# Expert look-ups, split last logits and counts on TensorE between the blocks and the expert tiles

**Trace summary.** The page is one execution under the profiler, slowest core; times in us unless marked ns, Lnnn a source line. Parts: engine busy times, 40 slices in busy tenths (PEclk is TensorE's granted clock), DMA queues, the critical chain, the costliest instruction groups (busy, mean ns, idle before and its releaser), DMA issues.

```text
span 207.8 us, 3816 instructions
## 1 busy us (share of the span) xinstructions
PE 171.1 (82%) x824; PEld 121.1 (58%) x825; DVE 164.4 (79%) x606; ACT 113.1 (54%) x294; POOL 139.9 (67%) x144
## 2 busy tenths in 40 slices
PE   0329698899898989531698899999999999999991
PEld 0215265757666638421365577777777777777770
DVE  2789899999999676794898998878787878795641
ACT  4689679998997770450143344444444444444430
POOL 1287889999999922004777777777777777654335
PEclk9999999879996969655589999999999999999999
DMA  6588356395989976580344333323333234211010
GB/s 161 186 303 303 114 192 198 123 371 172 341 288 268 304 201 205 152 267 26 104 106 115 120 93 114 103 88 105 95 100 103 84 88 104 110 46 53 34 57 0
DMA packets 20732, 31.16 MB, mean 150 GB/s; under 512 B 2559, under 2 KB 14343, under 8 KB 20713
## 3 DMA queue, kind: packets, MB, share of 16 engines
q1 hardware_dynamic: 16520, 21.24, 32.2%
q0 software_dynamic: 3744, 9.47, 15.1%
q10 hardware_dynamic: 448, 0.23, 0.4%
HBM read 22.41 MB, written 9.44 MB: 153 GB/s over the span
## 4 chain that ended last, share of the span: by engine, by line
PE 59%; DVE 24%; issue 6%; ACT 4%; DMA 3%; POOL 1%; SPq 1%; DVEq 0%; POOLq 0%; ACTq 0%
PE bank L818 20%; PE bank L838 14%; PE bank L715 5%; DVE sv L922 4%; PE bank L716 4%; PE bank L794 4%; PE bank L829 4%; DVE sk L922 3%; DVE six L902 3%; PE bank L727 3%; PE bank L685 3%; ACT shared L558 2%; DMA shared<-x 2%; DVE six L1078 1%; PE bank L705 1%
## 5 line engine op out<-in xcount | busy, mean ns | idle before, releaser
L465 POOL DMA_INDIRECT shared<-x_rows,get_id x39 | 37.8, 970 | 27.9 <-DVE get_id L1058 16.3
L818 PE MATMUL bank<-wgu,ngt 128*128 x156 | 54.4, 472 | 0.0
L471 POOL DMA_INDIRECT out<-ob,put_id x39 | 39.2, 1006 | 21.5 <-DVE ob L1154 12.9
L838 PE MATMUL bank<-wdn,hht 88*128 x156 | 40.0, 379 | 0.0
L640 ACT ACTIVATE sg<-bank,rstd 128x176 f32<-128x176 f32 x39 | 15.9, 407 | 37.0 <-PE bank L818 30.6
L818 PEld LDWEIGHTS bank<-wgu,ngt 128*128 128x128 f32 x156 | 27.4, 195 | 9.3 <-issue 1.1
L631 ACT ACTIVATE ngt<-bank 128x256 f32<-128x256 f32 x39 | 15.0, 384 | 26.5 <-PE bank L794 26.0
L838 PEld LDWEIGHTS bank<-wdn,hht 88*128 88x128 f32 x156 | 26.6, 190 | 2.2
L1138 DVE SCALAR_TENSOR_TENSOR hh<-bank,rstd,sg 128x176 f32<-128x176 f32 x39 | 15.5, 397 | 15.0 <-ACT sg L640 14.9
L794 PE MATMUL bank<-kc,ng 128*128 128x128 f32 x78 | 15.9, 286 | 7.9 <-DVE ng L1123 7.9
L409 POOL TENSOR_TENSOR x2t<-yt,shared 128x512 f32<-128x512 f32 x14 | 17.6, 1275 | 6.3 <-DVE yt L932 6.1
(11 more groups left out here) (103 smaller groups left out, 300.9 us busy)
## 6 DMA issues: line engine op xcount, KB each, us to landing
x_rows<-row SPq DMA_DIRECT2D x8, 528.0 KB, 5.3
shared<-ctx_t SPq DMA_DIRECT2D x8, 512.0 KB, 5.4
shared<-x_t SPq DMA_DIRECT2D x8, 512.0 KB, 4.6
shared<-x SPq DMA_DIRECT2D x7, 512.0 KB, 3.8
wgu<-gate_up_t SPq DMA_DIRECT2D x8, 352.0 KB, 5.4
wdn<-down_t SPq DMA_DIRECT2D x8, 176.0 KB
shared<-x_rows,get_id POOLq DMA_INDIRECT x39, 2.8
out<-ob,put_id POOLq DMA_INDIRECT x39, 2.4
```

What stands on the lines that cost most here:

```text
L465: pool.indirect_dma_start(out=xg[:, n, :], out_offset=None, in_=scratch, in_offset=bass.IndirectOffsetOnAxis(ap=get_id[:, n:n + 1], axis=0 ...
L471: pool.indirect_dma_start(out=out, out_offset=bass.IndirectOffsetOnAxis(ap=put_id[:, n:n + 1], axis=0), in_=ob[n % 4][:, :], in_offset=Non ...
L818: last = nc.tensor.matmul(gu_ps[k % 2][:, 0:2 * I], ngt[k][:, g, :], wgu_flat[:, g, bass.ds(at, 2 * I)], start=(g == 0), stop=(g == G - 1))
L838: last = nc.tensor.matmul(o_ps[k % 2][:, 0:C], hht[k][:, a, :], wdn_flat[:, a, bass.ds(at, C)], start=(a == 0), stop=(a == 1))
```

**Old kernel.**

| what | before |
|---|---|
| time, median of 3 runs | 209.03 us (208.55 to 209.23) |
| the profiled execution: time; its span | 209.81 us; 207.8 us |
| busy share of the span: PE, DVE, ACT, POOL | 82%, 79%, 54%, 67% |
| last logits end; ranks and counts end | 82.97 us; 85.35 us |
| SyncE issues the store of LATE; of FINAL; weight loads between them | 84.66 us; 87.76 us; 4 |
| first gather on GpSimd | 95.94 us |
| granted clock of TensorE, 78 to 83 us; 83 to 87; 87 to 97; 112 to 205 | 1.00; 0.71; 0.50; 1.00 |
| PE busy, 112 to 205 us | 90.36 of 93 us |

**Task.**

```python
def _L0_ffn_ref(hidden_states, router_w, gate_w, up_w, down_w):
    ...
    logits = jnp.einsum('th,eh->te', x, router_w)
    top_vals, top_idx = jax.lax.top_k(logits, TOP_K)
    top_w = jax.nn.softmax(top_vals, axis=-1)
    expert = top_idx[:, 0]
    weight = top_w[:, 0]
    gate = jnp.einsum('th,eih->eti', x, gate_w)
    up = jnp.einsum('th,eih->eti', x, up_w)
    act = jax.nn.silu(gate) * up
    out_e = jnp.einsum('eti,ehi->eth', act, down_w)
    combine = jax.nn.one_hot(expert, e, dtype=x.dtype) * weight[:, None]
    out = jnp.einsum('eth,te->th', out_e, combine)
    ...
x = x + _L0_xattn_ref(64, 64, 256, L0_xattn_w, L0_xattn_u, _layernorm(x, axis=-1), ctx_2048)
x = x + _L0_ffn_ref(_layernorm(x, axis=-1), L0_ffn_router_w, L0_ffn_gate_w, L0_ffn_up_w, L0_ffn_down_w)
```

**Change tried.** The one-hots of LATE and FINAL come from max and max_index on the logits in PSUM in place of five operations over a copy. FINAL's logits are accumulated half by half of the channels, the first half from the GpSimd part of the residual. The ranks are 35 matmuls that also accumulate the counts of the tiles before (32 with the all-ones matrix, each over the tiles behind it), and they replace the scan over the counts and the addition. The transposes of LATE's rows stand behind them on TensorE. The diff without the declarations:

```diff
@@ -204,8 +203,7 @@
         kt_ps, num_ps = bank[0:2], bank[4:6]
         decay_ps = (bank[3], bank[6])
         rwt_ps = bank[7][:, 0:G * E].rearrange("p (g e) -> p g e", e=E)
-        rank_ps = bank[0][:, 0:E * NT].rearrange("p (e i) -> p e i", e=E)
-        tot_ps = bank[1][:, 0:E * NT]
+        rank_ps = bank[1][:, 0:E * (NT + 1)].rearrange("p (e i) -> p e i", e=E)
         id_ps = bank[2][:, 0:2 * WIDE]
         ngt_ps, gu_ps, hht_ps, o_ps = bank[0:2], bank[2:4], bank[4:6], bank[6:8]
 
@@ -441,8 +440,6 @@
                 if active(s, 2):
                     residual(back(t, 2, 2))
 
-            nc.gpsimd.memset(same_e[:, :, 1:NT], 1.0)
-            nc.gpsimd.memset(same_e[:, :, 0:1], 0.0)
             nc.gpsimd.memset(one_b[:, :], 1.0)
             nc.gpsimd.memset(ones8[:, :], 1.0)
             nc.gpsimd.memset(expert_f[:, :], 0.0)
@@ -676,14 +673,25 @@
                 i, h = t
                 pi, ph = back(t, 1, 2)
                 wait(pe, x2t_ready[h], 2 * i + 2)
-                if t == FINAL:
-                    wait(pe, eb_ready[h], 2 * i + 1)
-                else:
-                    wait(pe, logit_read[ph], pi + 1)
+                wait(pe, logit_read[ph], pi + 1)
                 for j in range(JT):
                     for g in range(G):
                         last = nc.tensor.matmul(logits_of(t)[:, j, :], x2t[h][:, g, j * P:(j + 1) * P], rwt[:, g, :],
                                                 start=(g == 0), stop=(g == G - 1))
+                last.then_inc(logit_ready[h], 1)
+
+            def last_logits():
+
+                i, h = FINAL
+                wait(pe, eb_ready[h], 2 * i + 1)
+                for g in range(G):
+                    if g == 0:
+                        wait(pe, x2t_ready[h], 2 * i + 1)
+                    else:
+                        pe.wait_ge(last_half_ready, 1)
+                    for j in range(JT):
+                        last = nc.tensor.matmul(logits_of(FINAL)[:, j, :], x2t[h][:, g, j * P:(j + 1) * P], rwt[:, g, :],
+                                                start=(g == 0 and j == 0), stop=(g == G - 1 and j == JT - 1))
                 last.then_inc(logit_ready[h], 1)
 
             def rows(t, q):
@@ -727,6 +735,14 @@
                         last = nc.tensor.transpose(kt_ps[g][:, j * P:(j + 1) * P], xn[h][:, j, g * P:(g + 1) * P], ident)
                     last.then_inc(kt_ready[h], 1)
 
+            def rank(a, b, count):
+
+                pe.wait_ge(hot_ready, count)
+                for n in range(a, b):
+                    nc.tensor.matmul(rank_ps[:, :, n:NT + 1], one_b[:, :],
+                                     hot[:, :, n:n + 1].to_broadcast([P, E, NT + 1 - n]), start=(n == 0), stop=False)
+                return nc.tensor.matmul(rank_ps[:, :, a:b], order_b[:, :], hot[:, :, a:b], start=False, stop=(b == NT))
+
             def step(t, s):
                 if active(s, 2):
                     read_out(back(t, 2, 2))
@@ -759,14 +775,14 @@
             run_blocks(step, 3, BLOCKS + 1)
             read_out(FINAL)
             logits(LATE)
-            logits(FINAL)
+            last_logits()
+
+            pe.wait_ge(eb_ready[FINAL[1]], BLOCKS)
+            rank(0, NT - 2 * JT, 1)
+            rank(NT - 2 * JT, NT - JT, 2)
+            rank(NT - JT, NT, 3).then_inc(rank_ready, 1)
             rows(LATE, 0)
             rows(LATE, 1)
-
-            pe.wait_ge(hot_ready, 3)
-            nc.tensor.matmul(bank[0][:, 0:E * NT], order_b[:, :], hot[:, :, :].rearrange("p e i -> p (e i)"), start=True, stop=True)
-            nc.tensor.matmul(tot_ps, one_b[:, :], hot[:, :, :].rearrange("p e i -> p (e i)"),
-                             start=True, stop=True).then_inc(rank_ready, 1)
             rows(FINAL, 0)
             rows(FINAL, 1)
             pe.wait_ge(num_hi_ready, 2)
@@ -940,7 +956,8 @@
                 wait(dve, rows_ready[h], 2 * i)
                 wait(dve, logit_ready[h], i)
                 wait(dve, y_ready[h], 2 * i + G)
-                vec.tensor_tensor(x2t[h][:, 1, :], yt[h][:, 1, :], xt[h][:, 1, :], ALU.add).then_inc(x2t_ready[h], 1)
+                vec.tensor_tensor(x2t[h][:, 1, :], yt[h][:, 1, :], xt[h][:, 1, :], ALU.add)\
+                    .then_inc(last_half_ready if t == FINAL else x2t_ready[h], 1)
 
             def keep_logits(t):
 
@@ -970,6 +987,22 @@
                 link(vec.tensor_reduce(first[:, a:b], cand[:, a:b, :], AX.X, ALU.min))
                 vec.tensor_tensor(hot[:, :, a:b], kc[:, K_E8:K_E8 + E].unsqueeze(2).to_broadcast([P, E, b - a]),
                                   first[:, a:b].unsqueeze(1).to_broadcast([P, E, b - a]), ALU.is_equal).then_inc(hot_ready, 1)
+
+            def pick(t, at, a):
+
+                i, h = t
+                wait(dve, rows_out[h], 16 * i)
+                wait(dve, logit_ready[h], i + 1)
+                for j in range(JT):
+                    last = vec.max(row[h][:, j, TOP:TOP + 8], logits_of(t)[:, j, :])
+                link(last)
+                for j in range(JT):
+                    last = vec.max_index(place[:, at + j, :], row[h][:, j, TOP:TOP + 8], logits_of(t)[:, j, :])
+                last.then_inc(logit_read[h], 1)
+                dve.wait_ge(logit_read[h], i + 1)
+                vec.tensor_tensor(hot[:, :, a:a + JT], kc[:, K_IOTA:K_IOTA + E].unsqueeze(2).to_broadcast([P, E, JT]),
+                                  place[:, at:at + JT, 0].unsqueeze(1).to_broadcast([P, E, JT]), ALU.is_equal)\
+                    .then_inc(hot_ready, 1)
 
             def step(t, s):
                 before = back(t, 1, 2)
@@ -1004,25 +1037,17 @@
             first_best(0, NT - 2 * JT)
             divide(FINAL)
             add_half(FINAL)
-            keep_logits(LATE)
-            dve.wait_ge(logit_read[0], BLOCKS // 2)
-            first_best(NT - 2 * JT, NT - JT)
-            keep_logits(FINAL)
-            dve.wait_ge(logit_read[1], BLOCKS // 2)
-            first_best(NT - JT, NT)
+            pick(LATE, 0, NT - 2 * JT)
+            pick(FINAL, JT, NT - JT)
             dve.wait_ge(rank_ready, 1)
             dve.wait_ge(hot_ready, 3)
 
-            link(vec.tensor_tensor_scan(upto[:, :, :].rearrange("p e i -> p (e i)"), same_e[:, :, :].rearrange("p e i -> p (e i)"),
-                                        tot_ps, 0.0, ALU.mult, ALU.add))
-
-            link(vec.tensor_scalar(part_nt[:, :], upto[:, :, NT - 1], HALF, 1.0 / P, ALU.add, ALU.mult))
+            link(vec.tensor_scalar(part_nt[:, :], rank_ps[:, :, NT], HALF, 1.0 / P, ALU.add, ALU.mult))
             link(vec.tensor_scalar(nt_f[:, :], part_nt[:, :], ROUNDER, ROUNDER, ALU.add, ALU.subtract))
             link(vec.tensor_tensor_scan(end_f[:, :], ones8[:, :], nt_f[:, :], 0.0, ALU.mult, ALU.add))
             link(vec.tensor_sub(base[:, :], end_f[:, :], nt_f[:, :]))
-            link(vec.tensor_tensor(slot3[:, :, :], upto[:, :, :], rank_ps, ALU.add))
             link(vec.scalar_tensor_tensor(out=based[:, :, :], in0=base[:, :].unsqueeze(2).to_broadcast([P, E, NT]),
-                                          scalar=float(P), in1=slot3[:, :, :], op0=ALU.mult, op1=ALU.add))
+                                          scalar=float(P), in1=rank_ps[:, :, 0:NT], op0=ALU.mult, op1=ALU.add))
             link(vec.tensor_tensor(slot3[:, :, :], based[:, :, :], hot[:, :, :], ALU.mult))
             link(vec.reduce_sum(slot[:, :], slot3[:, :, :].rearrange("p e i -> p i e"), AX.X))
 
```

More of the change, by code:

```diff
@@ L152, in build @@
         hot = sb("hot", [P, E, NT], BF16)
+        place = sb("place", [P, 2 * JT, 8], mybir.dt.uint32)
         order_b = sb("order_b", [P, P], BF16)
@@ L156, in build @@
         tile_b = sb("tile_b", [P, NT, 2], BF16)
-        same_e = sb("same_e", [P, E, NT])
         ones8 = sb("ones8", [P, E])
-        upto = sb("upto", [P, E, NT])
         based = sb("based", [P, E, NT])
@@ L234, in build @@
             "at_lo_ready", "id_ready", "table_ready", "word_ready"))
+        last_half_ready = sem("last_half_ready")
         xg_in = sems("xg_in", LEAD)
```

**After the run.** The kernel now needs 0.89% more time.

| kernel | median | runs | ratio to the kernel before, 95% interval |
|---|---|---|---|
| before | 208.72 us (207.70 to 210.18) | 20 | |
| changed | 211.11 us (208.80 to 213.25) | 20 | 1.0089 (1.0061 to 1.0116) |

The change makes the kernel slower by about 0.9%. The ratio leaves out the executions more than 1.5% above the fastest of the same kernel; the two medians over all twenty stand 2.39 us, 1.15%, apart.

The account below looks back on a forecast made before the run. It took the last store to release the gather: late rows from 85.3 us plus 10.3 us land at 95.6 us, about 0.6 us later than before. It predicted 209.7 us, between 208.4 and 211.4; slower 0.48.

Parts of the forecast that it names:

- this mechanism: Between last logits and first gather: late rows stand behind the ranks, so the last store shifts and the gather waits for it.
- the 0.6 us that it added up: At the first gather: store landing at 95.6 us or later, past the old table's 95.06 us, so about 0.6 us later.
- the last store would replace the table: At the first gather: the store, landing at 95.6 us or later, releases it; the table comes near 93.8 us.
- the ranks would take 2.3 to 2.6 us: On TensorE behind the logits: 35 matmuls, 4,736 bf16 columns, about 2.3 us at clock 1.00; late rows wait 2.3 to 2.6 us.
- its two cases: Ranks on TensorE: at clock 1.00 the gather is about 0.6 us later; at the lower clock, 4.5 us and loss near 2.5 us.
- the table would come 1.2 us earlier: VectorE behind the ranks: scan (0.70 us) and add (0.43 us) leave with their gaps, so the table comes near 93.8 us.
- 10.3 us lie between the start of the late transposes and the last landing: Late rows to last landing: 10.3 us, from 82.82 to 93.15 us; counted from 85.3 us it gives 95.6 us or later.
- the look-ups shorten VectorE's way to the last one-hot by 0.6 us: On VectorE before the last one-hot: the look-ups save roughly 0.6 us, an estimate.
- the channel halves bring nothing: At the last logits: no gain, as TensorE is busy for all 5.00 us at clock 1.00, not waiting for the second half.

**Why the prediction was right, and where its sizes were off.**

The main cause of the slowdown is the store of the last block's rows. The change puts the row transposes of the last block but one behind the rank matmuls on TensorE; its store, the four weight loads that SyncE issues behind it and the last store shift with it, and the last store now lands after the table of row numbers (95.14 us against 91.99 us in the profile), so that it releases the first gather. Everything behind the gather takes the same 111.9 us as before. Two runs show it: moving those transposes alone in the kernel before cost 2.9 us (211.64 against 208.70 us), and issuing the weight loads ahead of the stores in the changed kernel took 3.0 us off it (211.11 to 208.08 us), while the same edit did nothing to the kernel before (208.86 us). A third run shows what is left: with those transposes put back ahead of the ranks in the changed kernel it took 209.88 us; the table released the gather again, but 1.3 us later behind the logits than before, as the ranks, behind the transposes, now ended 4.8 us behind the logits.

The prediction forecast this mechanism, a time of 209.7 us and slower as the likeliest outcome. The measured 211.11 us lie near the upper end of its range, and the loss is three to four times the 0.6 us that it added up, so several of its sizes were wrong, though it had the right mechanism. Point by point:

- That the last store would replace the table as what releases the gather: it did, in the changed kernel and with the late transposes alone.
- That the ranks would take 2.3 to 2.6 us of TensorE at full clock: this term was mis-sized. From the end of the logits they took 3.82 us, at a mean granted clock of 0.59, mostly the lower level; 3.52 us with the weight loads moved, also at 0.59. The prediction did price the lower clock, at 4.5 us and a loss near 2.5 us, but did not make it the likeliest case. The measured loss, 1.9 us by the ratio and 2.4 us by the medians, lies between its two cases.
- That the table would come 1.2 us earlier: it did not. VectorE's work behind the ranks did get shorter by 1.18 us (8.49 against 9.67 us), as summed from the scan and the addition, but the ranks ended 1.44 us later behind the logits, and the table came 12.35 us behind them against 12.07 us. What TensorE was given to accumulate cost a little more time than VectorE saved. With the store out of the way the changed kernel took 208.08 us, 0.3% below the 208.70 us of the kernel before but inside what those runs can resolve (ratio 0.9907 to 1.0012).
- That 10.3 us lie between the start of the late transposes and the last landing: it was 95.14 - 83.31 = 11.8 us. Most of the miss is a reading of the kernel before: the prediction took the landing to be where the DMA traffic sinks (93.15 us), but the profile has that store landing 6.3 us after its issue at 87.76 us, at 94.1 us. So the way was 11.3 us long already, and the store had 1.0 us to spare before the table and not the 1.9 us that the prediction read.
- That the look-ups shorten VectorE's way to the last one-hot by 0.6 us: from its first operation on the last logits to the one-hot it now takes 1.33 us, before 1.61 us, so 0.3 us; and it was off the path, as the one-hot was there at 81.08 us while TensorE worked through the ranks of the first six blocks until 83.19 us.
- That the channel halves bring nothing because TensorE is the limit there: so it was in the two runs of the changed kernel with the transposes or the weight loads moved, where the last logits follow the ones before without a gap. In the profile of the changed kernel they did wait, for GpSimd's half of the residual, which ended at 77.52 us, while VectorE's half ended at 78.06 us; there the halves allowed a start some 0.4 us sooner. It changed nothing for a gather that waits for the store.

By the Trainium skill ("DMA: Bandwidth & Descriptors", section "Queues, rings and completion order"), the descriptors of one issuing engine are consumed on each DMA engine in the order of its ring, though a later one may finish its write first. The traces agree with that order: right behind four weight loads the last store took 6.97 us from issue to landing, and with these issued earlier 3.2 us. These times alone do not tell an order from a shared rate.

What stays open: counted from the logits the gather starts 3.4 us later in the one profile of the changed kernel, while the medians differ by 2.4 us. The logits themselves ended between 79.64 and 82.97 us in the six profiles, 79.64, 81.64 and 82.48 us in the three with the change and 81.46, 82.28 and 82.97 us in the three without. The ranges overlap, and much of the 3.3 us between the profiles of the two kernels goes with the clock: over code that the change leaves alone, one block's logits came 9.65 us behind those of the block ahead in the profile of before (60.91 to 70.56 us) and 6.99 us in that of the changed kernel (61.46 to 68.45 us), with TensorE busy throughout 65 to 70 us at granted clocks of 0.74 and 1.00. No run varied the clock by itself, and one profile of each does not tell whether the change moved anything ahead of the logits.

**What to carry to other kernels.**

Before work is moved between engines at a joint of several waits, list all that the next stage waits for, with the slack of each, read from the landing and not from where the traffic sinks: here the store had 1.0 us, and a reordering on TensorE pushed its issue from 4.8 to 8.5 us behind the logits. When a transfer lands depends on its place in the program of the engine that issues it as well as on its data: here the same store took 6.97 us from issue to landing right behind four weight loads, and 3.2 us with these issued earlier. So loads that nobody awaits yet may belong in front of a store that somebody does. And work that TensorE takes over from VectorE is free only where TensorE is idle. Here 25 of the 35 rank matmuls need only the one-hots of the first six blocks, which were there at 75.48 us; but from then to the end of the last logits at 79.64 us TensorE was idle for only 0.37 us (placing them sooner was not tried).

**What the runs showed of the hardware.**

The 24 all-ones rank matmuls took 2.95 to 3.46 us for the same columns in the three kernels that have them, at mean granted clocks of 0.59 to 0.66 over the ranks. In two of them TensorE was busy without a gap from before 75 us to behind the ranks, and its granted clock was 1.00 from 75 to 79 us; it fell all the same, to 0.50 from 83 to 86 us with the transposes moved and from 83 to 85 us with the weight loads moved. What made it fall is not shown.

Each look-up of an index shows as two instructions, a load of the values (0.07 to 0.09 us) and the search (0.16 to 0.17 us for 8 values a partition). The Trainium skill ("VectorE: DVE Perf Modes", section "Two Vector instructions with no wait between them") lists MATCH_VALUE_LOAD and FIND_INDEX_8 as two instructions with one input each. The trace agrees that they are two: four look-ups make eight records, and take 0.66 us in a row (80.17 to 80.83 us).

VectorE's addition of 128x512 values for the last block took 1.26 us while GpSimd added its half at the same time (76.25 to 77.52 us), and 0.69 us in the kernel before, where GpSimd's had ended before VectorE's began. The block before it shows the same: in the changed kernel this addition took 1.11 us (from 72.54 us), with GpSimd's running from 71.81 to 73.10 us. In the other ten cases of the six profiles, the last two blocks of each, GpSimd's addition had ended first, and VectorE's took 0.67 to 0.69 us. The longer time thus goes with the overlap, about 0.4 us and 0.6 us more for 0.56 us and 0.72 us side by side; no run varied the overlap by itself.
